# Attention with a periodic relative term: computing 256 columns of it for the widest steps and adding them on VectorE

### What is the reference?

```python
ns = jnp.arange(n) + (MAXLEN - n)        # n = 512, MAXLEN = 256: negative indices wrap
ex = rel_embed[ns].reshape(n, NH, HD).transpose(1, 0, 2)
srel = srel_skew(jnp.einsum('bhnd,hmd->bhnm', qx, ex))
qk = (jnp.einsum('bhnd,bhmd->bhnm', qx, kx) + srel) * inv_dim
mask = 1000000000.0 * jnp.triu(jnp.ones((n, n), dtype=x.dtype), 1)
atten = jax.nn.softmax(qk - mask, axis=-1)
out = jnp.einsum('bhnm,bhmd->bhnd', atten, vx)
```

### What was edited?

The steps n = 10 to 15 of each head are "wide". For them, the relative term is computed for 256 columns instead of all (352 to 512), for two steps into the halves of one PSUM bank, which ScalarE copies to SBUF (`rr`, a ring of four). The score bank starts with the key products. The last 32 keys, where the mask lies, get their relative term by four 32-column matmuls in the bank, and `rr` has zeros there. VectorE adds `rr` to the scores and takes the minimum of the negated sum in one instruction, once for the first 64 to 224 keys and once for the last 288; the negated sums go to SBUF, and the exponential reads them there. Two tiny memsets stand around the first parts. The bank of a wide step is free after VectorE. The lags become 4, 6 and 8 steps, the exponential is issued 2 steps later, and both heads share one output bank. TensorE issues scores for two steps together. GpSimd waits for a head's values only ahead of their copy, not ahead of the masks.

```diff
-    TURN, PV, TURN_OUT = 2, 4, 6
+    EXP, TURN, PV, TURN_OUT = 2, 4, 6, 8
+    s_bank, t_bank, r_bank, o_bank = bank[0:S_BANKS], bank[S_BANKS:S_BANKS + T_BANKS], bank[6], bank[7]
+    WIDE = MAXLEN // TQ + 2
+    SPAN = MAXLEN + TQ
+    WIDES = TILES - WIDE
+    R_RING = 4
+    def wide_pairs(it, m):
+        return (it * HP + m // TILES) * (WIDES // 2) + (m % TILES - WIDE) // 2 + 1
...
                     pool.wait_ge(s_ok, it * STEPS - (HP - 1 - i) * TILES)
-                    pool.wait_ge(pv_ok, it * HP * NT - (HP - 1 - i) * NT)
-                    head(it, i)
+                    head(it, i, it * HP * NT - (HP - 1 - i) * NT)
...
+            def wide_max(it, m):
+                pair = (m, m + 1)
+                dve.wait_ge(s_ok, it * STEPS + m + 2)
+                dve.wait_ge(rc_ok, wide_pairs(it, m))
+                nc.vector.memset(gap[:, 0:1], 0.0)
+                for k in pair:
+                    n, w = k % TILES, (k % TILES + 1) * TQ
+                    nc.vector.tensor_tensor_reduce(out=pr[n][:, 0:w - SPAN], in0=s_bank[k % S_BANKS][:, 0:w - SPAN],
+                                                   in1=rr[:, k % R_RING, MAXLEN - (w - SPAN):MAXLEN], scale=-1.0, scalar=float(-NEG * 10),
+                                                   op0=ALU.add, op1=ALU.min, accum_out=negl[:, k % STEPS:k % STEPS + 1]).then_inc(first_ok, 1)
+                dve.wait_ge(first_ok, 2 * wide_pairs(it, m))
+                nc.vector.memset(gap[:, 1:2], 0.0)
+            def last_max(it, k):
+                n, w = k % TILES, (k % TILES + 1) * TQ
+                nc.vector.tensor_tensor_reduce(out=pr[n][:, w - SPAN:w], in0=s_bank[k % S_BANKS][:, w - SPAN:w],
+                                               in1=rr[:, k % R_RING, :], scale=-1.0, scalar=negl[:, k % STEPS:k % STEPS + 1],
+                                               op0=ALU.add, op1=ALU.min, accum_out=negm[:, k % STEPS:k % STEPS + 1]).then_inc(max_ok, 1)
...
+                early = m % 2 and m % TILES >= WIDE
+                if due(it, m) and not early:
                     row_max(it, m)
                 if m % 2:
...
                     if due(it, m - TURN - 1):
                         turned_copy(it, m - TURN - 1)
+                    if due(it, m) and early:
+                        row_max(it, m)
...
+                if n >= WIDE:
+                    nc.scalar.activation(pr[n][:, 0:(n + 1) * TQ], pr[n][:, 0:(n + 1) * TQ], ACT.Exp,
+                                         bias=negm[:, m % STEPS:m % STEPS + 1], scale=-1.0).then_inc(p_ok, 1)
+                    return
...
+            def relative_copy(it, m):
+                act.wait_ge(r_ok, wide_pairs(it, m))
+                if wide_pairs(0, m) > R_RING // 2:
+                    act.wait_ge(max_ok, it * STEPS + m - (R_RING if m % TILES >= WIDE + R_RING else TILES - R_RING) + 2)
+                nc.scalar.activation(rr[:, m % R_RING:m % R_RING + 2, 0:MAXLEN], r_bank[:, :].rearrange("p (r w) -> p r w", r=2), ACT.Copy).then_inc(rc_ok, 1)
...
-                    pe.wait_ge(p_ok, it * STEPS + m - S_BANKS + 1)
+                    freed = max_ok if (m - S_BANKS) % TILES >= WIDE else p_ok
+                    pe.wait_ge(freed, it * STEPS + m - S_BANKS + 1)
+            def relative(it, m):
+                i, n, t, r = where(m)
+                if n >= WIDE and m % 2 == 0 and wide_pairs(0, m) > 1:
+                    pe.wait_ge(rc_ok, wide_pairs(it, m) - 1)
+                w = (n + 1) * TQ
+                lo, hi = (w - SPAN, w - TQ) if n >= WIDE else (0, w)
+                to = r_bank[:, m % 2 * MAXLEN:(m % 2 + 1) * MAXLEN] if n >= WIDE else s_bank[m % S_BANKS]
...
+                        last = nc.tensor.matmul(to[row:row + 32, 0:hi - lo], qd[i][:, first // QB, 32 * c:32 * c + 32],
+                                                rel[i][:, N - first + lo:N - first + hi], start=True, stop=n >= WIDE, skip_group_check=True)
...
+                if n >= WIDE:
+                    for k in range(2):
+                        first = n * TQ + k * QB
+                        for c in range(2):
+                            row = 64 * k + 32 * c
+                            nc.tensor.matmul(s[row:row + 32, w - TQ:w], qd[i][:, first // QB, 32 * c:32 * c + 32],
+                                             rel[i][:, N - first + w - TQ:N - first + w], start=False, stop=False, skip_group_check=True)
...
+            def scores(it, pair):
+                wide = pair[0] % TILES >= WIDE
+                if wide:
+                    for m in pair:
+                        relative(it, m)
+                for m in pair:
+                    enter(it, m)
+                    if not wide:
+                        relative(it, m)
+                    products(it, m)
```

More of the change, by code:

```diff
@@ L194, in __init__ @@
         self.pt = [tmp(f"pt{t}", [P, t + 1, PER, P]) for t in range(NT)]
-        self.negm = tmp("negm", [P, HP * TILES])
+        self.rr = tmp("rr", [P, 4, MAXLEN + TQ])
+        self.negm, self.negl = tmp("negm", [P, HP * TILES]), tmp("negl", [P, HP * TILES])
+        self.gap = tmp("gap", [1, 2])
         self.ot = [tmp(f"ot{i}", [P, N]) for i in range(HP)]
@@ L427, in attend @@
     rel, qr, qd, ks, qs, vh, pr, pt = a.rel, a.qr, a.qd, a.ks, a.qs, a.vh, a.pr, a.pt
-    negm, ot, rec, q_in = a.negm, a.ot, a.rec, a.q_in
+    rr, gap, negm, negl, ot, rec, q_in = a.rr, a.gap, a.negm, a.negl, a.ot, a.rec, a.q_in
     ready = [sem(f"b_head_in{i}") for i in range(HP)]
@@ L435, in attend @@
     pv_ok = sem("b_out")
+    tail_ok = sem("b_no_relative_for_own_keys")
+    first_ok, r_ok, rc_ok = sem("b_max_of_first_keys"), sem("b_relative"), sem("b_relative_copied")
     ot_ok, ott_ok, rec_ok, o_ok = sem("b_out_copied"), sem("b_out_turned"), sem("b_recip"), sem("b_out_done")
     S_BANKS, T_BANKS = 4, 2
-    s_bank, t_bank, o_banks = bank[0:S_BANKS], bank[S_BANKS:S_BANKS + T_BANKS], bank[6:6 + HP]
+    s_bank, t_bank, r_bank, o_bank = bank[0:S_BANKS], bank[S_BANKS:S_BANKS + T_BANKS], bank[6], bank[7]
[5 more added lines that the diff above has]
+        return (it * HP + m // TILES) * (WIDES // 2) + (m % TILES - WIDE) // 2 + 1
     assert STEPS % S_BANKS == STEPS % T_BANKS == 0
@@ L497, in _, with head @@
         def _(pool):
-            def head(it, i):
+            def head(it, i, written=None):
                 for k, blocks in enumerate((slice(0, FIRST), slice(FIRST, N // QB))):
@@ L505, in head @@
                         ALU.mult).then_inc(qd_ok, 1)
+                if written is not None:
+                    pool.wait_ge(pv_ok, written)
                 nc.gpsimd.tensor_copy(vh[i][:, :, 0:HD], v_all[:, :, bass.ds((it * HP + i) * HD, HD)]).then_inc(vh_ok, 1)
+            for r in range(4):
+                nc.gpsimd.memset(rr[:, r, MAXLEN:], 0.0).then_inc(tail_ok, 1)
             for i in range(HP):
@@ L523, in _ @@
                 nc.vector.memset(ot[i][:, :], 0.0).then_inc(o_ok, 1)
+            dve.wait_ge(tail_ok, 4)
+            def wide_max(it, m):
[15 more added lines that the diff above has]
+                                               op0=ALU.add, op1=ALU.min, accum_out=negm[:, k % STEPS:k % STEPS + 1]).then_inc(max_ok, 1)
             def row_max(it, m):
                 n = m % TILES
+                if n >= WIDE:
+                    if m % 2 == 0:
+                        wide_max(it, m)
+                    last_max(it, m)
+                    return
                 dve.wait_ge(s_ok, it * STEPS + m + 1)
@@ L537, in out_copy @@
                 dve.wait_ge(pv_ok, it * HP * NT + (h + 1) * NT)
-                nc.vector.tensor_copy(ot[h % HP][:, :], o_banks[h % HP][:, :]).then_inc(ot_ok, 1)
+                nc.vector.tensor_copy(ot[h % HP][:, :], o_bank[:, :]).then_inc(ot_ok, 1)
             def finish(it, h):
                 dve.wait_ge(ott_ok, it * HP + h + 1)
-                turned = o_banks[h % HP][:, :].rearrange("p (t b v) -> p t b v", t=NT, b=NB)
+                turned = o_bank[:, :].rearrange("p (t b v) -> p t b v", t=NT, b=NB)
                 nc.vector.reciprocal(rec[:, :, :], turned[:, :, :, HD]).then_inc(rec_ok, 1)
@@ L551, in step @@
             def step(it, m):
-                if due(it, m):
+                early = m % 2 and m % TILES >= WIDE
+                if due(it, m) and not early:
                     row_max(it, m)
@@ L576, in turned_copy @@
                                      ACT.Copy).then_inc(ev[1], 1)
+            def relative_copy(it, m):
[3 more added lines that the diff above has]
+                nc.scalar.activation(rr[:, m % R_RING:m % R_RING + 2, 0:MAXLEN], r_bank[:, :].rearrange("p (r w) -> p r w", r=2), ACT.Copy).then_inc(rc_ok, 1)
             def step(it, m):
-                if due(it, m):
-                    probabilities(it, m)
+                if m % 2 == 0 and m % TILES >= WIDE and due(it, m):
+                    relative_copy(it, m)
+                if due(it, m - EXP):
+                    probabilities(it, m - EXP)
```

(29 more changed lines are left out.)

### Where does the old version spend its time?

The page is one execution under the profiler, slowest core; times in us unless marked ns, Lnnn a source line. Parts: engine busy times, 40 slices in busy tenths (PEclk is TensorE's granted clock), DMA queues, the critical chain, the costliest instruction groups (busy, mean ns, idle before and its releaser), DMA issues. The chain is left out here.

```text
span 662.1 us, 21773 instructions
## 1 busy us (share of the span) xinstructions
PE 564.5 (85%) x8300; PEld 357.3 (54%) x8300; DVE 432.9 (65%) x1239; ACT 328.7 (50%) x691; POOL 193.5 (29%) x165
## 2 busy tenths in 40 slices
PE   3517899999999999999999686978969869779785
PEld 2304566666666666666666543545646436446562
DVE  6523556566665656666665458868976796869767
ACT  2423455555555555555555422567722515577423
POOL 4026202333321233331120423006832340048422
PEclk9867999999999999999999978799988896989969
DMA  8972432344443234444310430010000100000001
GB/s 205 266 226 82 109 79 85 80 116 116 110 104 82 79 88 116 116 109 104 90 47 2 135 105 1 0 25 15 3 1 1 35 2 0 17 21 3 2 0 33
DMA packets 40309, 46.56 MB, mean 70 GB/s; under 512 B 7104, under 2 KB 31936, under 8 KB 40256
## 3 DMA queue, kind: packets, MB, share of 16 engines
q1 hardware_dynamic: 40256, 45.85, 26.3%
HBM read 38.63 MB, written 7.21 MB: 69 GB/s over the span
## 5 line engine op out<-in xcount | busy, mean ns | idle before, releaser
L569 ACT ACTIVATE pr<-psum,negm 128x32 f32<-128x32 f32 (+15 forms) x256 | 121.9, 487 | 128.4 <-DVE negm L528 125.5
L603 PE MATMUL psum<-rel,qd 128*32 128x32 f32 (+15 forms) x2048 | 162.7, 403 | 19.3 <-DMA qs<-q_parts 19.3
L528 DVE TENSOR_REDUCE negm<-psum 128x1 f32<-128x32 f32 (+15 forms) x256 | 111.5, 441 | 92.0 <-PE psum L613 86.8
L501 POOL TENSOR_TENSOR qd<-qr,cst 128x512 f32<-128x512 f32 (+1 forms) x32 | 76.3, 2383 | 243.0 <-PE psum L637 182.4
L623 PE MATMUL psum<-cst,pr 128*128 128x128 f32 x640 | 98.4, 285 | 0.5 <-DVE pt L534 0.4
L623 PEld LDWEIGHTS psum<-cst,pr 128*128 128x128 f32 x640 | 67.8, 141 | 21.1 <-issue 12.7
L534 DVE COPY pt<-psum 128x128 f32<-128x128 f32 (+3 forms) x128 | 62.2, 486 | 23.5 <-PE psum L623 23.1
L609 PE MATMUL psum<-ks,qs 96*32 96x32 bf16 (+15 forms) x1024 | 77.1, 283 | 0.0
L575 ACT ACTIVATE pt<-psum 128x128 f32<-128x128 f32 (+3 forms) x128 | 55.5, 433 | 26.6 <-PE psum L623 25.6
L1473 PE MATMUL psum<-ex_sb,c_xnT 128*128 128x512 f32 x128 | 62.4, 638 | 2.7 <-DVE res L1017 2.6
L603 PEld LDWEIGHTS psum<-rel,qd 128*32 128x32 f32 x2048 | 40.6, 111 | 44.1 <-DMA qs<-q_parts 19.6
(11 more groups left out here) (179 smaller groups left out, 784.2 us busy)
## 6 DMA issues: line engine op xcount, KB each, us to landing
qr<-q_late SPq DMA_DIRECT2D x16, 768.0 KB, 6.7
rel<-in_relx SPq DMA_DIRECT2D x16, 272.0 KB, 6.4
qr<-q_late SPq DMA_DIRECT2D x16, 256.0 KB, 4.0
q_parts<-qpt SPq DMA_DIRECT2D x12, 256.0 KB, 4.6
qs<-q_parts SPq DMA_DIRECT2D x16, 192.0 KB
cum_l<-in_head_sel SPq DMA_DIRECT2D x8, 384.0 KB, 7.4
qs<-q_parts SPq DMA_DIRECT2D x16, 128.0 KB
k_parts<-kpt SPq DMA_DIRECT2D x12, 128.0 KB, 5.0
```

The costliest lines, as they stand in the source:

```text
L501: nc.gpsimd.tensor_tensor(qd[i][:, blocks, :].rearrange("p k (b a) -> p b k a", a=QB), qr[i][:, :, :].rearrange("p b (k a) -> p b k a", a= ...
L528: nc.vector.tensor_reduce(negm[:, m % STEPS:m % STEPS + 1], s_bank[m % S_BANKS][:, 0:(n + 1) * TQ], AX.X, ALU.max, negate=True).then_inc(m ...
L569: nc.scalar.activation(pr[n][:, 0:(n + 1) * TQ], s_bank[m % S_BANKS][:, 0:(n + 1) * TQ], ACT.Exp, bias=negm[:, m % STEPS:m % STEPS + 1]).t ...
L603: nc.tensor.matmul(s[row:row + 32, 0:w], qd[i][:, first // QB, 32 * c:32 * c + 32], rel[i][:, N - first:N - first + w], start=True, stop=F ...
```

### How long did it take before?

| what | value |
|---|---|
| time, median of 3 runs | 658.0 us (656.33 to 659.87) |
| profiled execution: its time, its span | 663.95 us, 662.1 us |
| busy in the span: PE, PEld, DVE, ACT, POOL | 564.5, 357.3, 432.9, 328.7, 193.5 us |
| relative matmuls (L603) | 2048, 162.7 us busy |
| row maxima (L528) | 256, 111.5 us busy |
| exponentials (L569) | 256, 121.9 us busy |

### Faster or slower?

Slower: a run takes 8.5% more time than it did.

The changed kernel takes 713.9 us (713.57 to 716.48, 4 runs), the kernel before, measured beside it, 658.93 us: a ratio of 1.0845, interval 1.0796 to 1.0894. It is 55 us slower, where 14 us faster was forecast. In the profiled executions (after: span 714.3 us) the attention, from TensorE's first relative matmul to VectorE's last output, grew from 315.7 us (54.43 to 370.14) to 371.1 us (56.26 to 427.34). So the whole loss lies there.

The account below looks back on a forecast made before the run. The prediction took TensorE to bound the attention. From 658 us it took 24 us of relative matmuls and added 10 us for stalls, drain and the shared bank: 644 us, between 636 and 656, with faster at 0.79.

Parts of the forecast that it names:

- The step that failed: Attention: TensorE, busy 49.69 of 50 us, sets the pace; TensorE time taken away shortens the span if VectorE and ScalarE keep up.
- The strongest way to the other side: VectorE's fused accumulating pass takes twice the plain two-input pass: about 19 us a head, time near 670; slower given 0.11.
- the 10 us charged for stalls and drain: Added to the forecast time: 8 us of stall in the heads, 2 us for longer drain and shared output bank.
- The 1.5 us a head of saved TensorE time: Relative matmuls of the six widest steps: 864 fewer columns at 1.72 ns, 24 us saved in 16 heads.
- the 5.2 worked out for them: VectorE's maxima in the six wide steps, two two-input passes each: 5.2 us a head instead of 3.65.
- a second input was to cost 50 ns in every pass: VectorE's two-input passes in the wide steps: some 50 ns more than a reduce, from 743 against 692 ns.
- The term that was too small: Stall within the wide pairs, where VectorE needs 2.5 to 2.9 us and TensorE 2.1 to 3.0: 0.5 us a head.
- The earlier masks of GpSimd: POOL's masks made earlier in the attention: no gain, since TensorE does not wait for them.
- The 2 us that were charged for the longer drain and the shared output bank: Added to the forecast time for the longer drain and the output bank that both heads share: 2 us.

### Why was the prediction wrong?

**The main cause.** The change added 96 matmul records and 96 weight loads a pass to TensorE's loop, from about 1618 to 1808 instructions, and the body no longer stayed with the engine. Each of the repeated passes fetched it anew: 87 instruction packets instead of 33, at 16.5 KB each. TensorE then stood still for 39.3 us in waits that the profile puts down to "issue", with no work of another engine that ended them, more than half of it (22.9 us) at the start of a pass, behind the six jumps back, and in the pass looked at its clock fell to 0.50 for some 6 us behind those waits. With the same matmuls in the same order, but TensorE's loop written out so that it never jumps back, the changed kernel took 655.65 us instead of 713.9. That is 58 us (62 by the ratios to the kernel before, which was measured beside each) for the repeated fetch and what follows from it. Even in the changed kernel a head without a jump in it takes 18.6 us, as when written out; one with a jump takes 27.7 to 29.6.

**What else points to it.** With the causal mask of a step made by one matmul instead of four the body has 1616 instructions; then the waits on issue were gone and the packets back at 33. With the wide steps' mask put in by VectorE's addition instead of matmuls the body has 1712, and the waits were there as with 1808 (37.6 us; the kernel took 703.79). The kernel before, with nothing changed but two passes in its loop body, took 687.02 us in one run and waited 22.4 us on issue. The shared output bank, the longer lags and VectorE's passes are all in the written-out kernel too, so they are not the cause of the loss.

**The step that failed.** The prediction said that TensorE was busy 49.69 of 50 us and that TensorE time taken away shortens the span as long as VectorE and ScalarE keep up. Both engines did keep up, within 0.8 us a head. The step counted TensorE's columns and left out its instructions: the change takes columns away by adding matmuls, and the sum had no term for a loop that grows. The strongest way to the other side was misjudged as well. It was the fused pass at twice the cost of a plain one, with 19 us a head on VectorE and a time near 670; the pass took 511 ns over 288 columns, against 458 for the reduce of before. Nor would that have given 670 by the prediction's own figures: 19 us is less than the 19.3 that a head took before, so with the 10 us charged for stalls and drain it comes to some 663.

**The terms that held.** The 1.5 us a head of saved TensorE time were right: written out, a head takes 18.59 us instead of 19.30, and TensorE waits 0.79 us in it for VectorE, together 1.50 us. VectorE's passes took 4.9 us a head, a little less than the 5.2 worked out for them. In part that is luck: a second input was to cost 50 ns in every pass, but the first parts took no longer than plain reduces (386 against 391 ns at 224 columns), and only the last parts took 53 more.

**The term that was too small.** 0.5 us a head was charged for VectorE falling behind; it is 0.79 us, 13 us in 16 heads instead of 8. By the timeline it does not come of too much work on VectorE but of its order, which was not tried by a run: the maxima of the widest pair, which wait for ScalarE's copy, stand ahead of the copy of a transpose that the value matmuls need. Written out, most heads are therefore 0.7 us shorter, and not the 0.9 that the forecast of 14 us comes to. Five heads lose 8 us more around the 5.5 us of waits on issue that are left. So in the profiled executions the attention is 3.6 us shorter than before (312.1 against 315.7). The median time is 7 us shorter (655.65 against 662.57); the rest of that lies behind the attention, in parts that the change does not touch; they took 285 to 292 us in the profiled executions of all seven kernels. With one mask matmul a step in both kernels the change was worth 17.5 us, 14.1 of them in the attention: there the waits on issue were nil, and the wait for VectorE was 0.52 us a head. That the dearer masks hid a part of it may be, but was not tried.

**The earlier masks of GpSimd** gained nothing, as was said: in the attention, from 60 us on, TensorE's list of waits names GpSimd neither before nor after.

The Trainium skill, page Runtime: NRT & Kernel Launch, section Instruction fetch mechanics, says that TensorE's instructions are refilled in 16 KiB blocks, that straight code is streamed mostly unseen, and that a taken branch to code not loaded waits for its fetch. The traces agree: 16.5 KB a packet, 5.5 us of waits in the written-out code, 39.3 us in the loop. It puts TensorE's store at 2048 instructions; here a loop of 1712 was already fetched anew in each pass and one of 1618 was not, and the measurement decides.

**What stays open.** Where between 1618 and 1712 the bound lies, and whether it moves with where the loop begins, was not tried. Nor was a changed order on VectorE, nor the kernel before with its loop written out; from 60 us on its attention has one wait on issue, of 1.7 us, so little could be gained there that way. Why the waits in the midst of a pass, 16.4 us in the loop, shrink too when it is written out stays open. The share of the low clock was not measured apart. An estimate from the trace: the six heads with a jump in them are 62 us longer than their neighbours, and 35 of these are waits, which leaves some 27 for the clock. The 2 us that were charged for the longer drain and the shared output bank were not measured apart either.

### What carries over to other kernels?

When a change splits work into more instructions, count the instructions of the hardware loop on that engine, fp32 matmuls and weight loads as often as the trace records them (a relative matmul here leaves two records of each), and look at the instruction queue's packets. If they rise with the turns of the loop and the engine waits on "issue", the body no longer stays, and a few more instructions can cost far more than the work they save: here 190 more saved 24 us of matmuls and cost some 58. The loop written out gave the time back; a shorter body ended the waits too, but the matmul that shortened it here was itself dear. A wait on issue in the midst of a group with no semaphore is the sign.

### What did the runs show of the hardware?

A matmul over all 128 output columns between sets of four that run side by side over 32 each is dear. With the mask made that way it was 0.44 us from the key products to the next step instead of 0.23, and the kernel before took 698.55 us instead of 657.6, with fewer matmuls and fewer instructions. The full-width matmul starts 0.32 us behind the first key product (202.59 to 202.91) where the four started 0.21 behind it (149.00 to 149.21), and the next step starts 0.12 us behind it instead of 0.02. The Trainium skill, page TensorEngine Tiling (Array Packing), section Key Properties, says that a change of tiling mode drains TensorE; the trace agrees, with 0.21 us more for this pair of changes.

An accumulating pass of VectorE leaves a second record that reads the accumulator, 83 ns. In the changed kernel's timeline one such record starts at 167.89 us, inside the pass before it (167.61, 0.36 us long), and the next pass starts at 167.89 as well; so no time of its own is seen for it there.
